# The last channel's clamp behind the neighbour logic, and the DRAM factors ordered by channel

## The edit

The clamp of the last channel, and the wait for it, move on VectorE from in front of the logic to behind it; the products still follow both. The DRAM tensor of the factors changes from (partition, channel and element) to (channel, partition, element), so that the channels up to the last one which a gather may read are one stretch, and the gathers name that stretch as their source. The addresses are worked out for the new order: a partition is FA elements from the next instead of 4 FA, a channel 128 FA instead of FA.

```diff
@@ def offset(i):
     c, ki, kj = elem(i)
-    return float(c * FA + ki * W + kj)
+    return float(c * P * FA + ki * W + kj)
@@ SyncE
                 for c in range(CG):
                     sp.wait_ge(s_clamp, CG * L + c + 1)
-                    sp.dma_start(kept[L][:, c * FA:(c + 1) * FA], shared[:, c * FA:(c + 1) * FA]).then_inc(s_kept[c], 16)
+                    sp.dma_start(kept[L][c], shared[:, c * FA:(c + 1) * FA]).then_inc(s_kept[c], 16)
@@ GpSimd, constants
-            link(pool.iota(where[:, :], [[CW, NCH], [0, NJ]], base=-EDGE * W, channel_multiplier=CG * FA))
+            link(pool.iota(where[:, :], [[CW, NCH], [0, NJ]], base=-EDGE * W, channel_multiplier=FA))
             link(pool.iota(first_image[:, :], [[0, 1]], base=0, channel_multiplier=1))
-            link(pool.iota(where[:, 0:NJ], [[0, NJ]], base=0, channel_multiplier=CG * FA))
+            link(pool.iota(where[:, 0:NJ], [[0, NJ]], base=0, channel_multiplier=FA))
@@ GpSimd, fetch
                     pool.indirect_dma_start(nb[:, n % NSLOT, at:at + size], None,
-                                            kept[L].rearrange("p (e o) -> (p e) o", o=1),
+                                            kept[L][0:LAST_C[j] + 1].rearrange("c p (e o) -> (c p e) o", o=1),
                                             IndirectOffsetOnAxis(where[:, n:n + 1], 0)).then_inc(s_near[n % NSLOT], 16)
@@ VectorE
                 ins.then_inc(s_stat, 1)
                 dve.wait_ge(s_stat, L + 1)
-                for c in range(len(CLAMP_AT), CG):
-                    clamp(c)
-                dve.wait_ge(s_clamp, CG * (L + 1))
 
                 dve.wait_ge(s_comb, L + 1)
...
                 dve.tensor_scalar(weight[:, :], wsel[:, 0, :], 1.0 / CG, None, ALU.mult).then_inc(s_w, 1)
                 dve.wait_ge(s_w, L + 1)
+                for c in range(len(CLAMP_AT), CG):
+                    clamp(c)
+                dve.wait_ge(s_clamp, CG * (L + 1))
@@ kernel
-    kept = [nc.dram_tensor(f"factors_{n}", (P, CG * FA), F32).ap() for n in range(2)]
+    kept = [nc.dram_tensor(f"factors_{n}", (CG, P, FA), F32).ap() for n in range(2)]
```

## What the kernel has to compute

```python
# feature = _gn(x); Cg = 4 channels in each of G = 16 groups, K = 3
slices = [feature[:, :, ki:ki + Hm, kj:kj + Wm] for ki in range(K) for kj in range(K)]
motif = jnp.stack(slices, axis=2).reshape(B, G, Cg * 9, L).reshape(B, G, 9, Cg, L)
gram = jnp.einsum('bgjcl,bgjdl->bgjcd', motif, motif)
sq = jnp.einsum('bgjcl,bgjcl->bgjc', motif, motif)
d2 = jnp.where(eye, jnp.inf, sq[..., :, None] + sq[..., None, :] - 2.0 * gram)
nn_idx = jnp.argmin(d2, axis=-1)
u_max = jnp.max(nn_idx, axis=-1)                       # which of four windows is the neighbour
c_max = jnp.sum(nn_idx == u_max[..., None], axis=-1)   # how often it was picked
motif_nn = jnp.take_along_axis(motif, u_max[..., None, None], axis=3)
term = jnp.floor(motif * motif_nn * c_max[..., None, None] / Cg)
out_ser = motif * batch_mask + term
# the 36 windows are then added back at their (ki, kj) places: the fold
```

## Baseline

| quantity | before |
|---|---|
| median of 3 runs | 1397.95 us (1397.12 to 1399.06) |
| the profiled execution | 1399.41 us, span 1397.6 us |
| VectorE (DVE) busy | 1163.2 us, 83% |
| ScalarE (ACT) busy | 817.5 us, 58% |
| TensorE (PE) busy | 793.9 us, 57% |
| GpSimd (POOL) busy | 486.9 us, 35% |
| VectorE idle before the products of line 377 | 30.1 us, 21.6 of it ended by GpSimd's margins |
| 126 gathers, issue to landing | 5.0 us median |
| 8 stores of a channel, issue to landing | 6.9 us median |
| mean granted clock of TensorE | 0.872 |

### Its profile

How to read it: one execution, slowest core, us unless ns; L and a number is a source line. 1 busy time by engine, 2 the same in 40 slices (tenths; PEclk the granted TensorE clock), 3 DMA queues, 4 the chain that set the end, 5 groups by cost and what they waited for, 6 DMA issues and landing times.

```text
span 1397.6 us, 11587 instructions
## 1 busy us (share of the span) xinstructions
PE 793.9 (57%) x3134; PEld 409.6 (29%) x3134; DVE 1163.2 (83%) x1419; ACT 817.5 (58%) x649; POOL 486.9 (35%) x504
## 2 busy tenths in 40 slices
PE   0666049999136556555407650599991355555554
PEld 0322024444023333333203320244440233333332
DVE  5788189988889999999548880899888899989995
ACT  0442056437378998989304420564373799879984
POOL 3545034040054454545005440340400554535550
PEclk9998569999669999999757985699996799989998
DMA  7029900003243323332390399000032433373354
GB/s 284 0 34 118 119 0 0 0 0 138 86 133 89 111 88 101 91 98 79 80 203 0 43 118 110 0 0 1 0 138 86 134 98 101 98 195 97 101 128 121
DMA packets 17595, 119.69 MB, mean 86 GB/s; under 512 B 4896, under 2 KB 5152, under 8 KB 14752
## 3 DMA queue, kind: packets, MB, share of 16 engines
q1 hardware_dynamic: 7488, 67.32, 22.6%
q0 software_dynamic: 10080, 52.08, 12.8%
HBM read 61.97 MB, written 28.70 MB: 65 GB/s over the span
## 4 chain that ended last, share of the span: by engine, by line
DVE 33%; PE 25%; DMA 15%; issue 14%; ACT 6%; SPq 3%; POOL 2%; DVEq 1%; ACTq 0%; POOLq 0%
DVE work L377 11%; PE banks L1206 11%; DMA work<-factors,where 7%; PE banks L1164 7%; DMA act_a<-shared 7%; PE banks L1242 4%; DVE work L989 3%; DVE act_a L1096 3%; DVE work L1084 3%; PE banks L1219 3%; SPq L459 2%; DVE shared L976 2%; DVE shared L941 2%; DVE work L1088 2%; ACT shared L742 2%
## 5 line engine op out<-in xcount | busy, mean ns | idle before, releaser
L377 DVE SCALAR_TENSOR_TENSOR work<-work,weight,shared 128x2016 f32<-128x2016 f32 (+2 forms) x252 | 398.4, 1607 | 30.1 <-POOL work L606 21.6
L593 POOL DMA_INDIRECT work<-factors,where x126 | 259.8, 2062 | 401.0 <-DVE work L377 242.0
L766 ACT ACTIVATE work<-work 128x2016 int16<-128x2016 f32 x168 | 314.8, 1875 | 89.8 <-DVE work L377 89.8
L1242 PE MATMUL banks<-work,by_half 128*128 128x336 f16 x1008 | 187.9, 326 | 287.3 <-DVE work L1084 163.9
L989 DVE CUSTOM_DVE_ANT_1 work<-shared 128x4418 uint8<-128x4418 f32 (+2 forms) x56 | 265.0, 4787 | 0.1
L770 ACT ACTIVATE work<-work 128x2016 f16<-128x2016 int8 x112 | 210.9, 1883 | 3.6
L1242 PEld LDWEIGHTS banks<-work,by_half 128*128 128x128 f16 x1008 | 91.1, 102 | 378.7 <-DVE work L1084 196.9
L1242 PE MATMUL banks<-work,by 128*128 128x336 f16 x1008 | 183.0, 321 | 0.0
L1206 PE MATMUL banks<-shared,ident 128*128 128x470 f32 x240 | 112.8, 552 | 41.0 <-DVE shared L941 30.4
L822 DVE BATCH_NORM_STATS2 work<-shared x256 | 100.0, 457 | 29.1 <-DMA shared<-act_a 25.4
L1242 PEld LDWEIGHTS banks<-work,by 128*128 128x128 f16 x1008 | 103.5, 103 | 53.3
(11 more groups left out here) (165 smaller groups left out, 993.2 us busy)
## 6 DMA issues: line engine op xcount, KB each, us to landing
factors<-shared SPq DMA_DIRECT2D x8, 2352.0 KB, 6.9
act_a<-shared SPq DMA_DIRECT2D x32, 576.0 KB, 33.7
shared<-in_x_dram SPq DMA_DIRECT2D x2, 4608.0 KB, 18.8
shared<-act_a SPq DMA_DIRECT2D x16, 576.0 KB, 10.8
out_dram<-act_a SPq DMA_DIRECT2D x6, 1008.0 KB, 11.4
work<-factors,where POOLq DMA_INDIRECT x126, 5.0
out_dram<-act_a SPq DMA_DIRECT2D x2, 912.0 KB, 16.4
out_dram<-act_a SPq DMA_DIRECT2D x2, 336.0 KB, 4.0
```

The costliest lines, as they stand in the source:

```text
L377: eng.scalar_tensor_tensor(out=pt[:, m % NBUF, k0:k1 + 1, :], in0=wins, scalar=weight[:, j:j + 1], in1=f, op0=ALU.mult, op1=ALU.mult).then ...
L593: pool.indirect_dma_start(nb[:, n % NSLOT, at:at + size], None, kept[L].rearrange("p (e o) -> (p e) o", o=1), IndirectOffsetOnAxis(where[: ...
L766: act.activation(first.bitcast(I16), pt[:, m % NBUF].rearrange("p k e -> p (k e)"), ACT.Copy, bias=-0.5, scale=2.0).then_inc(s_q, 1)
L1242: ins = pe.matmul(banks[:, 2 * c + h, 0:HB], lhs[:, :], part.bitcast(F16)[:, at:at + HB], start=(K * ki + k == 0 and lhs is by_half), stop ...
```

## Forecast, written ahead of the run

The prediction took a serial VectorE chain between the statistics and each layer's first product as the bound. Gains of 8.5 to 9.8 and 8.0 to 9.3 us sum to 16.5 to 19, taken as 18: 1380 us, range 1375 to 1387.

## Timing with the edit

New time over old: 0.9942, so faster.

| | before | after | after / before |
|---|---|---|---|
| median time | 1397.84 us (1396.55 to 1399.10, 6 runs) | 1389.81 us (1387.60 to 1393.12, 6 runs) | 0.9942 (0.9927 to 0.9956) |
| span of the profiled execution | 1397.6 us | 1387.9 us | |
| VectorE idle before the products, ended by GpSimd | 21.6 us | 22.1 us | |
| 126 gathers, busy on GpSimd | 259.8 us | 266.9 us | |

The change is faster by 8.0 us, less than half of the 18 us that were forecast and outside the range.

The account below looks back on a forecast made before the run.

Parts of the forecast that it names:

- The logic fits into VectorE's wait for ScalarE: Before the last channel's clamp: the 4.65 us of selection logic would run from about 372.25 to 376.9, clamp staying at 377.13.
- The first product starts 8.5 to 9.8 us earlier in layer one and 8.0 to 9.3 in layer two: End of each layer's VectorE chain: first gather issued under the clamp, so layer one's first product moves from 392.00 to 382.0-383.5.
- the lower bounds: Gains of 8.5 and 8.0 us to each layer's first product, if two gather issues ahead of the margins take 2.80 us each.
- The stage behind should simply shift: Products after the first in each layer: paced by VectorE's products, they should move earlier by the same gain.
- The rival of the prediction, slower gathers from the new addresses: All 126 gathers: new strides land each later, 0.3 us on each costing 38 us, about 1418 us; slower given 0.03.

## Looking back

### Why the prediction was half right: the second gather now meets the last store

The kernel became 8.0 us faster (1397.84 to 1389.81 us); the forecast was 1380 us, 18 us faster. It gained because VectorE's selection logic now runs while VectorE waits for ScalarE, which took 11.0 us of that wait away over both layers. It gained less than forecast because the gathers, GpSimd's indirect DMAs for the products, started earlier and ran into SyncE's store of the last channel: VectorE's wait for the second gather grew from 0.48 us to 4.16 and 4.19 us in the two layers.

- **The logic fits into VectorE's wait for ScalarE: right.** The wait ahead of the last channel's clamp fell from 5.70 and 5.71 us to 0.18 and 0.19 in the two layers. The logic started 0.83 us after TensorE's sum of the statistics began, against 0.77 forecast, took 4.63 us, against 4.65, and ended 0.2 us ahead of the clamp.
- **The first product starts 8.5 to 9.8 us earlier in layer one and 8.0 to 9.3 in layer two: just missed.** It was 8.3 and 7.8 us. That the lower bounds came so close is partly luck. They allowed 2.80 us for each of the two gathers that GpSimd issues ahead of the first product, 5.60 together; the issues took 1.20 and 4.55 us in layer one, 5.75 together. The first was not slowed at all (1.20 us before as well), though most of it lay under the clamp; the second, 0.95 us before, ended only 0.8 us after the clamp that it ran under. The Trainium skill, GPSIMD Engine Reference, section "Key points", says that GpSimd shares its SBUF interfaces with VectorE and contends with instructions that have two SBUF inputs. The clamp has two, and the second issue agrees: 4.55 us under it, 0.95 us in a run in which the clamp was held back until the issue was over. The first issue, which began 0.2 us ahead of the clamp, shows nothing of it.
- **"The stage behind should simply shift": this step failed.** The products that need the second gather came only 4.6 and 4.1 us earlier. VectorE waited 4.16 us for them in layer one where it had waited 0.48, because the second gather landed 7.5 us after its issue had ended (383.39 to 390.92).
- **The main cause of the shortfall is the store of the last channel.** It is sent when the clamp ends and fills the DMA engines for some 7 us (401 GB/s and a DMA share of 1.01 from 384 to 387 us). Its start did not move. Before, the logic and the issue of the first gather lay in that time, so the store delayed little: the first gather's margins came 4.5 us after its issue began in layer one, against 3.95 in a run where no store was near. The change pulled the gathers into it: in the 4.6 us after its issue, not one packet of the second gather moved, and 1.81 MB of the store did. With that store sent 23.5 us earlier, the same bytes with another channel's values, so that the last channel's own are never stored, the wait was back at 0.48 us and the kernel took 1380.3 us (1382.6 in the profiled execution), about what had been forecast. With the store doubled it took 1394.8 us, and the waits of a layer for the first gathers grew from 5.67 to 8.27 us.
- **The slow issue of the second gather is not a cause of its own.** With the store sent early it stayed at 4.55 us and cost no more than the 1.52 us that VectorE waits ahead of the first product. With the clamp held until the second gather was issued, this gather landed in time, but the third met the store and VectorE waited 2.61 us for it, besides the 2.65 us of the hold; the time was 1387.95 us, about as without the hold.
- **The rival of the prediction, slower gathers from the new addresses: did not happen.** The new order with the clamp in its old place took 1.0005 of the time before (0.9994 to 1.0017).

The account over both layers, from the waits in the profiles: those for ScalarE fell by 11.0 us (5.70 + 5.71 to 0.18 + 0.19); those for TensorE's sum, which the forecast had counted, added 1.8 (0.89 in each layer). VectorE's waits for the first two gathers, which the lower bounds had falling from 10.8 us to 3.6 (1.3 behind the clamp and the old 0.48 in each layer), rose to 11.4 us. That leaves 11.0 - 1.8 - 0.6 = 8.6 us, beside 8.0 between the medians and 9.7 between the spans of the two profiled executions. With 3.6 in place of 11.4 the same account gives 16.4 us, so this one term is about the whole miss against the lower end of the forecast, and 7.4 of its 7.8 us are the wait for the second gather. What the prediction did not ask was what the DMA engines did in the stretch into which it moved the gathers. The trace of the kernel before has the answer: a share of 0.95 and 401 GB/s from 384 to 387 us.

On why the two meet, the Trainium skill, DMA: Bandwidth & Descriptors, section "Issuing engines are not separate DMA queues", has it that DMAs started by different engines run on the same 16 DMA engines and interleave. The trace agrees in part: from 388 us on the gather's packets ran beside the store's, and with a second store queued behind the first the gather landed 0.7 us later, not the 7 us of a whole store; but ahead of that the store ran alone for 4.6 us while the gather had been issued.

### What to carry to other kernels

When a wait is filled, what comes behind it starts earlier, and so do its transfers: look at the DMA share of the stretch that they move into, not only at the engines on the chain. A large store that begins where the chain used to pause costs little only as long as nothing else needs the DMA engines; here it gave back nearly half of what the first products had gained (3.7 of 8.3 us in layer one). Sending it early brought that back here; making it smaller was not tried. When one transfer is moved out of the way, check which is next: with the second gather issued ahead of the store, the wait for it (4.16 us) came back in good part as one for the third (2.61 us).

### What the runs showed of the hardware that I had not expected

- GpSimd's issue of an indirect gather took 0.95 to 1.20 us with VectorE idle and 4.55 to 4.73 us when it began under a clamp of 5.06 us; it then ended about 0.8 us behind the clamp's end. An issue that began 0.2 us ahead of the clamp and ran on under it took 1.20 us in layer one and 1.06 in layer two, as without it. One that began 2.3 us into the clamp took 3.55 us. Under the first pair of products it took 2.80 us.
- A gather whose issue ended just as a store of 2.41 MB began to move had to wait for 1.81 MB of it before its first packet, 4.6 us, in the kernel after and with the store doubled alike; the rest of the store, and the second one, ran beside it.
- A bare semaphore increment behind two gathers on GpSimd reached VectorE before the second gather's issue had begun: the clamp that waited for it began at 376.10 us, the issue at 377.40. A one-column memset in its place ran at 379.35, right behind the issue, and held the clamp to 379.56.
